# Splitting the recurrence's weights in order of need, and starting the router inside the second feed-forward

### What is the reference?

```python
# layer 0, second block: T = 4 steps, 1024 rows each
def step(c, xt):
    ft = sigmoid(xt @ wf.T + c @ uf.T + bf)
    it = sigmoid(xt @ wi.T + c @ ui.T + bi)
    gt = tanh(xt @ wc.T + c @ uc.T + bc)
    c = ft * c + it * gt
    return (c, None)
c_final, _ = scan(step, c0, x)
h = tanh(einsum('tbi,oi->tbo', x, wo) + c_final @ uo.T + bo)

# layer 1, second block: 4096 tokens, 8 experts
x_red = x @ w_red
wg_n = wg / maximum(norm(wg, axis=1, keepdims=True), 0.0001)
gates = softmax(x_red @ wg_n.T, axis=1)
scores, idx = max(gates, axis=1), argmax(gates, axis=1)
h = gelu(take_expert(x @ W1 + b1, idx))
o = take_expert(h @ W2 + b2, idx) * scores[:, None]

# around each block
h = layernorm(x) * (1 + cb) + sb
x = x + gb * block(h)
```

### Which lines change?

In `ffn`, the row of output biases has a semaphore of its own, awaited by VectorE ahead of `take_cu`. The weights are split in the order in which they are used: those of x for the three gates on VectorE ahead of the first normalization, those of c on GpSimd, the two output matrices last. h is split and awaited in two pieces (`k`). The second half's first group is normalized and transposed within the first half's last step, evacuated at the third output piece (`n == 2`) and split at the fourth.

In `mlp` of the second half, four groups' router statistics, two groups' normalized rows and the gate matrix are worked out; each finished group of `X` is stored to DRAM during the feed-forwards. In `moe`, the choice is taken in two halves, the first after the seventh group; row and tile one-hots are fp32r, the row one-hots are the stationary operand, and place and rest are summed apart, which leaves no transpose. The square root and reciprocal of the gate's norm become a power on GpSimd.

```diff
# ffn
-                sp.dma_start(bo[:], ...).then_inc(w_loaded, 16)
+                sp.dma_start(bo[:], ...).then_inc(bo_loaded, 16)
...
                 rstd(0)
-                pool.wait_ge(w_high, 2)
-                low_part(pool, w[:, 1, 4:8], c.w_ffn[:, 4:8], w[:, 0, 4:8]).then_inc(w_low_pool, 1)
+                pool.wait_ge(w_high, 3)
+                pool.wait_ge(h_low, KD)
+                low_part(pool, w[:, 1, C_PART], c.w_ffn[:, C_PART], w[:, 0, C_PART]).then_inc(w_low_pool, 1)
+                rstd(1)
+                pool.wait_ge(xhat_ready, 2)
+                low_part(pool, w[:, 1, 6:8], c.w_ffn[:, 6:8], w[:, 0, 6:8]).then_inc(w_low_pool, 1)
...
# ScalarE; X_PART, C_PART = slice(0, 6, 2), slice(1, 6, 2)
-                act.wait_ge(w_loaded, 32)
-                for n in range(2):
-                    act.copy(w[:, 0, 4 * n:4 * n + 4], c.w_ffn[:, 4 * n:4 * n + 4]).then_inc(w_high, 1)
+                act.wait_ge(w_loaded, 16)
+                for part in (X_PART, C_PART, slice(6, 8)):
+                    act.copy(w[:, 0, part], c.w_ffn[:, part]).then_inc(w_high, 1)
...
-                        if n == 5 and h + 1 < HALVES:
+                        if n == 2 and h + 1 < HALVES:
                             evacuate(h + 1, 0)
...
# TensorE
-                pe.wait_ge(w_loaded, 32)
+                pe.wait_ge(w_loaded, 16)
                 first_step()
                 transposes(0)
-                pe.wait_ge(w_low, 1)
-                pe.wait_ge(w_low_pool, 1)
                 for h in range(HALVES):
                     for b in range(B):
                         gates(h, b, 0)
-                        if b + 1 < B:
+                        if h * B + b + 1 < HALVES * B:
                             transposes(h * B + b + 1)
                         gates(h, b, 1)
...
-                        if n == 4 and h + 1 < HALVES:
-                            transposes((h + 1) * B)
...
# VectorE
                 def h_split(h, b):
-                    dve.wait_ge(hT_ready, h * 2 * B + 2 * b + 2)
-                    low_part(dve, hT[:, b, 1], h_in[:], hT[:, b, 0]).then_inc(h_low, 1)
+                    for k in range(KD):
+                        dve.wait_ge(hT_ready, h * 2 * B + 2 * b + k + 1)
+                        low_part(dve, hT[:, b, 1, k], h_in[:, k], hT[:, b, 0, k]).then_inc(h_low, 1)
...
-                layernorm(0)
+                look(0)
+                dve.wait_ge(w_high, 1)
+                low_part(dve, w[:, 1, X_PART], c.w_ffn[:, X_PART], w[:, 0, X_PART]).then_inc(w_low, 1)
+                normalize(0)
...
-                dve.wait_ge(w_high, 1)
-                low_part(dve, w[:, 1, 0:4], c.w_ffn[:, 0:4], w[:, 0, 0:4]).then_inc(w_low, 1)
                 h_split(0, 0)
                 for h in range(HALVES):
                     for b in range(B):
-                        if b + 1 < B:
+                        if h * B + b + 1 < HALVES * B:
                             layernorm(h * B + b + 1)
...
-                    if h + 1 < HALVES:
-                        layernorm((h + 1) * B)
...
-                        if n == 6 and h + 1 < HALVES:
+                        if n == 3 and h + 1 < HALVES:
                             h_split(h + 1, 0)

# mlp, second half
+LOOK = [(0, 1), (0, 3), (1, 0), (1, 7)]
+SHIFT = [(0, 7), (1, 1), (2, 0), (2, 4)]
+def router_look(c, dve, q):        # statistics of group q
+    for t in range(TJ):
+        last = dve.bn_stats(c.rt_stats[:, t, :], c.X[:, q * TJ + t, :])
+    ...
+    for t in range(TJ):
+        last = dve.bn_aggr(c.rt_mv[:, q % 4, t, :], c.rt_stats[:, t, :])
+def router_root(c, pool, q):       # eps, then power -1/2, on GpSimd
+def router_shift(c, dve, q):       # -mean * rstd
+def router_normalize(c, act, q):
+    act.wait_ge(c.shared("rt_shifted"), q + 1)
+    for t in range(TJ):
+        last = act.activation(c.rt_xhat[q % 2][:, t, :], c.X[:, q * TJ + t, :], ACT.Identity,
+                              bias=c.rt_shift[:, q % 4, t:t + 1], scale=c.rt_rs[:, q % 4, t:t + 1])
...
+            if h == 1:                        # ScalarE, behind the last step
+                for q in range(2):
+                    router_normalize(c, act, q)
...
+            def gate(m):                      # TensorE, last group's steps
+                if m == 0:
+                    pe.matmul(tp[0:GR, 0, 0:E_], ones, wsq, start=True, stop=True).then_inc(norm_ready, 1)
+                if m == 6:
+                    for k in range(KD):
+                        last = pe.matmul(tp[:, 1, k * E_:(k + 1) * E_], w_redT[:, k * P:(k + 1) * P], wgT,
+                                         start=True, stop=True)

# moe, router
-                    act.wait_ge(norm_ready, 1)
-                    act.activation(wsq[:], np_[0:GR, 0:E_], ACT.Sqrt).then_inc(sqrt_ready, 1)
-                    normalize(0)
-                    normalize(1)
+                    normalize(2)
...
                     for q in range(QS):
                         take_turned(q)
-                        if q + 2 < QS:
-                            normalize(q + 2)
-                    act.wait_ge(m_ready, 1)
-                    act.activation(W, W, ACT.Exp).then_inc(exp_ready, 1)
-                    act.wait_ge(score_ready, 1)
-                    act.wait_ge(x_stored, 16 * QS)
-                    for q in range(QS):
-                        ... scale rows by score, 4 per group
+                        if q + 3 < QS:
+                            normalize(q + 3)
+                        if q == 5:
+                            exponentials(0)
+                        if q == 6:
+                            gates(0)          # scale rows by score, 4 per group
+                    gates(1)
+                    gates(2)
+                    exponentials(1)
+                    for q in range(3, QS):
+                        gates(q)
+                    act.wait_ge(one_hot, 1)
+                    act.wait_ge(const_ready, 3)
+                    act.activation(place_in_tile[:, :, 0, :], in_tile, ACT.Copy, scale=place[:, 0:1]
+                                   ).then_inc(place_ready, 1)
...
                     for t in range(TILES):
                         if t % 8 == 0:
                             pe.wait_ge(in_row_ready, t // 8 + 1)
-                        last = pe.matmul(np_[0:NT, 0:P], in_tile[:, t, :], in_row[:, t // 8 % 2, t % 8, :],
+                        last = pe.matmul(np_[:, 0:2 * NT], in_row[:, t // 8, t % 8, :],
+                                         place_in_tile[:, t].rearrange("p a n -> p (a n)"),
                                          start=(t == 0), stop=(t == TILES - 1))
...
-                    pe.wait_ge(invs_ready, 1)
-                    pe.transpose(tp[:, 0, 0, 0:NT], invs[:], c.ident[0:NT, 0:NT]).then_inc(tokens_ready, 1)
...
# VectorE
                     for q in range(QS):
                         modulate(q)
-                        ... (q == 0: take the gate matrix) elif q + 1 < QS: shifts(q + 1)
-                        if q + 2 < QS:
-                            look(q + 2)
-                    dve.wait_ge(lp_ready, QS)
-                    ... the choice, 32 tiles at once
+                        if B <= q + 3 < QS:
+                            router_shift(c, dve, q + 3)
+                        if q + 4 < QS:
+                            router_look(c, dve, q + 4)
+                        if q == 6:
+                            choice(0)         # waits for the logits of groups 0 to 3
+                    choice(1)
...
                     for n in range(4):
-                        if n >= 2:
-                            dve.wait_ge(in_row_used, n - 1)
-                        dve.tensor_tensor(in_row[:, n % 2], row_of[:, 8 * n:8 * n + 8].unsqueeze(2)...
+                        dve.tensor_tensor(in_row[:, n], row_of[:, 8 * n:8 * n + 8].unsqueeze(2)...
```

More of the change, by code:

```diff
@@ L126, in lasting, with dram_rows @@
     c.rows1 = c.sb("rows1", [P, B, 6, DM])
+    c.rt_stats = c.sb("rt_stats", [P, TJ, 6])
+    c.rt_mv = c.sb("rt_mv", [P, 4, TJ, 2])
+    c.rt_ve = c.sb("rt_ve", [P, TJ])
+    c.rt_rs = c.sb("rt_rs", [P, 4, TJ])
+    c.rt_shift = c.sb("rt_shift", [P, 4, TJ])
+    c.w_gate = c.sb("w_gate", [P, KD, E_])
+    c.rt_xhat = [c.rows1[:, :, n, :] for n in range(2)]
+    c.row_dram = c.nc.dram_tensor("row_dram", (TILES * P, 3 * DM), F32, kind="Internal").ap()
+QS = 2 * B
+def dram_rows(c, q, part):
+    h, b = q // B, q % B
+    at = b * S + h * TJ * P
+    return c.row_dram[at:at + TJ * P, part * DM:(part + 1) * DM].rearrange("(t p) n -> p t n", p=P)
@@ L727, in gates @@
                 def gates(h, b, ch):
-                    pe.wait_ge(h_low, h * B + b + 1)
+                    if b == 0 and h == 0 and ch == 0:
+                        pe.wait_ge(w_low, 1)
+                    if b == 1 and h == 0 and ch == 0:
+                        pe.wait_ge(w_low_pool, 1)
                     if b:
@@ L1608, in mlp, with _ @@
     with nc.Block() as block:
+        @block.sync
```

(58 more changed lines are left out.)

242 lines of the change are left out of this document (111 added, 131 removed).

### What does the profiler show before the change?

The page is one execution under the profiler, slowest core; times in us unless marked ns, Lnnn a source line. Parts: engine busy times, 40 slices in busy tenths (PEclk is TensorE's granted clock), DMA queues, the critical chain, the costliest instruction groups (busy, mean ns, idle before and its releaser), DMA issues. The chain is left out here.

```text
span 1278.8 us, 24371 instructions
## 1 busy us (share of the span) xinstructions
PE 1053.4 (82%) x9655; PEld 913.6 (71%) x9656; DVE 808.6 (63%) x1476; ACT 669.4 (52%) x1095; POOL 379.0 (30%) x319
## 2 busy tenths in 40 slices
PE   6979996997993896776899788676689959399996
PEld 5658886996992475655799537565679949389996
DVE  6795674548648649975766605996754565645554
ACT  6563632533422556884554255788364535455552
POOL 1000001004004318990110131898000021045553
PEclk9989997998996997998899899899899965699998
DMA  8050002000000000011000000002000069444441
GB/s 284 1 139 1 1 1 103 1 1 1 2 1 1 1 9 27 28 44 37 1 1 2 1 0 14 28 27 76 1 1 1 1 205 355 145 144 133 138 137 47
DMA packets 45658, 68.42 MB, mean 54 GB/s; under 512 B 5793, under 2 KB 37298, under 8 KB 45428
## 3 DMA queue, kind: packets, MB, share of 16 engines
q1 hardware_dynamic: 39224, 45.39, 10.7%
q0 software_dynamic: 4992, 19.54, 4.9%
q10 hardware_dynamic: 1344, 2.11, 0.5%
HBM read 46.02 MB, written 17.73 MB: 50 GB/s over the span
## 5 line engine op out<-in xcount | busy, mean ns | idle before, releaser
L1200 ACT COPY at_area<-at_work 128x512 f32<-128x512 f32 (+1 forms) x120 | 81.3, 720 | 84.7 <-PE at_work L1308 36.8
L52 DVE TENSOR_TENSOR ml_rT<-ml_r_in,ml_rT 128x512 fp32r<-128x512 f32 x64 | 44.2, 690 | 73.7 <-ACT ml_r_in L1671 73.5
L1670 ACT ACTIVATE ml_rT<-ml_f,cols 128x512 fp32r<-128x512 f32 x64 | 44.3, 692 | 87.1 <-PE ml_f L47 87.1
L2293 PE MATMUL moe_up<-moe_hsT,moe_w_up 128*128 128x128 f32 x624 | 77.7, 279 | 0.0
L1348 PE MATMUL at_work<-l_k_room,at_area 32*32 32x128 f32 x2048 | 48.5, 295 | 31.7 <-DVE l_t_room L1507 29.4
L2293 PEld LDWEIGHTS moe_up<-moe_hsT,moe_w_up 128*128 128x128 f32 x624 | 74.5, 195 | 0.1
L2307 PE MATMUL moe_dn<-moe_w,moe_aT 128*128 x312 | 73.8, 380 | 0.0
L45 PE MATMUL ml_f<-ml_w,ml_rT 128*128 128x256 f32 x256 | 72.5, 283 | 0.0
L47 PE MATMUL ml_f<-ml_w,ml_rT 128*128 128x256 f32 x256 | 72.4, 283 | 0.0
L46 PE MATMUL ml_f<-ml_w,ml_rT 128*128 128x256 f32 x256 | 72.4, 283 | 0.0
L1308 PE MATMUL at_work<-w_qk,l_H 128*128 128x512 f32 x128 | 61.3, 635 | 10.9 <-ACT l_H L1196 10.9
(11 more groups left out here) (337 smaller groups left out, 3335.4 us busy)
## 6 DMA issues: line engine op xcount, KB each, us to landing
moe_w<-in_moe_w SPq DMA_DIRECT2D x16, 512.0 KB, 10.1
row_dram<-X SPq DMA_DIRECT2D x16, 512.0 KB, 5.2
l_k_room<-at_area SPq DMA_DIRECT2D x128, 32.0 KB, 1.8
row_dram<-moe_hrow SPq DMA_DIRECT2D x8, 512.0 KB, 7.7
X<-in_x SPq DMA_DIRECT2D x6, 512.0 KB, 9.6
rows<-mod_rows_dram SPq DMA_DIRECT2D x1, 3072.0 KB, 11.3
w_ffn<-in_w_ffn SPq DMA_DIRECT2D x1, 2048.0 KB, 15.7
l_k_room<-in_w SPq DMA_DIRECT2D x2, 1024.0 KB, 5.1
```

The lines of the kernel that those rows point to most:

```text
L1200: return act.copy(out, in_)
L1670: act.activation(rT[:, n % RING, 0, :], f1[:, n % 2, :], ACT.Relu, bias=c.cols[:, col:col + 1])
L2293: last = pe.matmul(up[:, j % 2, m, :], w_up[:, j % 2, k, m * P:(m + 1) * P], hsT[:, j % 2, k, :], start=(k == 0), stop=(k == KD - 1))
```

### How fast was the old version?

| | |
|---|---|
| timed runs | 1283.22 us (1282.67 to 1284.09) |
| profiled execution, its time | 1280.53 us |
| its span | 1278.8 us |
| TensorE matmuls busy | 1053.4 us, 82% |
| VectorE busy | 808.6 us, 63% |
| ScalarE busy | 669.4 us, 52% |
| GpSimd busy | 379.0 us, 30% |

### What happened to the run time?

The kernel now needs 1.1% less time.

The changed kernel takes 1268.95 us, the median of 4 runs (1268.27 to 1269.53), against 1283.65 us for the kernel before beside it (1282.67 to 1285.29): ratio 0.9888, with an interval of 0.9872 to 0.9903, so 14.7 us by the medians and 12.5 to 16.4 by the interval.

A forecast was written before the change was run, and what follows sets the result against it. The prediction took TensorE to carry the program for 82% of the span, with VectorE the limit between the halves. Savings of 5.5 + 3.5 + 10 - 0.5 = 18.5 us off 1283.2 gave 1264.5 us, range 1257 to 1271.

The forecast's parts named there:

- the largest term: Router: earlier first transposes, the groups' pace and the shorter inversion were together to save 10 us.
- the term for the middle of the recurrence: Between the recurrence's halves: the fifth normalization moves into slack and the split at the end moves up, -3.5 us.
- The first transposes: Router start: with statistics, gate and two normalized groups ready, only two modulating passes of some 1.2 us remain, -6 us.
- The groups' pace with the choice of an expert: Router's eight groups: TensorE's own pace as before, half the choice costing +1.5 before the eighth group and saving 1.2 behind.
- The inversion: Router: 64 passes of 9.77 us become 32 that closely follow four 1.23 us comparisons, -4.2 us.
- The start of the recurrence: Recurrence start: no wait for the bias row, three matrices split ahead of the normalization, first gates near 217, -5.5 us.
- The stores of X: Feed-forwards and router: stores of X move to idle queues and save nothing by themselves.
- The feed-forward: Feed-forward: TensorE's small gate products add some 0.5 us.
- The rival: Statistics and gate waits stretch the full feed-forward by 8 us, ScalarE delays the inversion by 12: 1285 us; slower, chance 0.02.

The follow-up runs named there:

- the router's part alone: The changed kernel with the function `ffn` of the kernel before, so the recurrence as before and the router's part kept: 1274.98 us, ratio 0.9923.
- the recurrence's part alone: The kernel before with the changed `ffn`, feed-forwards and router as before: 1279.02 us, ratio 0.9970.

### Why was the prediction right in its range, and where its terms missed?

The forecast was 1264.5 us (1257 to 1271), 18.5 us off: 5.5 at the start of the recurrence, 3.5 between its halves, 10 in the router, less 0.5 in the feed-forward. The time is 1268.95 us, ratio 0.9888 (0.9872 to 0.9903). The range holds it, the sign and the largest term are right, and the term for the middle of the recurrence is wrong.

- **Main cause: the router, 10.6 us of it, and in that the early groups.** From the feed-forward's last sum to the first gather it took 80.9 us and takes 70.3. With the router's part alone the kernel takes 1274.98 us (ratio 0.9923, 0.9900 to 0.9947); with the whole change but the four early groups' statistics and rows put back behind the barrier it takes 1278.63 (0.9960, 0.9941 to 0.9980), and its router is 7.1 us longer by the stages (feed-forward 2, at a lower granted clock over its first 15 us, 0.77 for 0.89, adds 1.6). So 7.1 of the 10.6 us are work that moved from behind the barrier to a feed-forward where VectorE and ScalarE had time for it.
- **The first transposes, forecast -6: measured -6.2** (9.71 to 3.55 us after the last sum). Only the two modulating operations of 1.2 us each are left ahead of them.
- **The groups' pace with the choice of an expert, forecast +0.3: measured -1.5** (47.0 to 45.5 us from the first transposes to the counts). The forecast took TensorE's own pace as unchanged; 1.2 us of this are also the early groups', since with them behind the barrier the stage takes 46.8.
- **The inversion, forecast -4.2: measured -2.9** (12.46 to 9.54 us). The forecast had the 32 products following four comparisons of 1.2 us "closely", ending with them. They take 0.22 us each, 7.02 in all at the lower clock level, so TensorE and not VectorE sets the end, and VectorE waits 2.47 us for the last.
- **The start of the recurrence, forecast -5.5: measured -6.3** (15.9 to 9.6 us from the first statistics to the first gate product). Splitting three matrices costs 1.72 us on VectorE and not the 3.8 estimated: the 5.01 us split that the estimate was scaled from stood beside one of 4.51 us on GpSimd, while the same operation alone takes 2.29 us elsewhere in the kernel before. That the forecast came close all the same is in part luck, as the split isn't last on the chain: the normalization behind it still waits 1.25 us for GpSimd's root. The first step, no longer held up by a load of 5.2 us, runs at the upper clock, 2.81 us in place of 5.28.
- **Between the halves, forecast -3.5: this is the step that failed.** It said that the normalization of the second half's first group, 4.6 us of VectorE, moves into slack. Between the halves only 1.2 us are won (28.3 to 27.1 us from the last state to the sixth group's transposes); TensorE's wait there grew from 5.11 to 6.10 us and now ends with VectorE's sums instead of the low parts. And the first half, forecast unchanged, takes 3.5 us more (67.4 to 70.9). There TensorE had been idle 0.28 us of 67.39; it has no slack to give. Its idle time is now 2.27 us: it waits 0.94 us for the second group's rows, whose root on GpSimd stands behind a weight split of 3.48 us, and 0.60 us for the moved group's rows; and the eight transposes of that group are 1.09 us of work where every microsecond counts. With that group put back between the halves the two stretches take 98.6 us together against 98.0, 98.7 with the recurrence's part alone, and 95.7 before. So moving it is worth about nothing (0 to 0.6 us), and the loss comes mostly with the rest of the new order, which begins the gates sooner and leaves splits to run beside them. Its size is 1.7 to 3 us in the first half: 70.4 us with the group put back, against 67.4 in the kernel before and 68.7 in the kernel that has the old recurrence and the new router. Of the 1.7 us 1.3 are idle time; no run changed the order of these jobs one by one, so which of them costs what is read from the trace and not shown by a run. In all the recurrence gives 4.5 us (195.9 to 191.4), not 9. With its part alone the kernel takes 1279.02 us, ratio 0.9970 (0.9957 to 0.9983), 3.8 us.
- **A tempting reading that fell.** The first pair of state updates takes 2.88 us where it took 0.88, beside a subtraction of 2.88 us on GpSimd. With that subtraction made later the pair takes 0.88 us again, and the stretch 70.7 us in place of 70.9, the kernel 1270.59 (0.9890, 0.9870 to 0.9910): the 2 us lay in slack.
- **The stores of X, forecast nothing: so it is by the stages.** With them back in the router's queue ScalarE waits 3.73 us for them, and every stage of the router is the changed kernel's to 0.02 us; the kernel takes 1271.13 us (0.9903, 0.9884 to 0.9923), an interval that overlaps that of the change.
- **The feed-forward, forecast +0.5: measured +1.0** (104.8 to 105.8 us). The statistics cost nothing: at one clock the block takes 107.3 us without them and 107.3 to 107.4 with them. What is left stands at the gate's products, 0.8 us of TensorE. The rival (8 us on the feed-forward and 12 on the inversion by VectorE's extra statistics, 1285 us) did not occur: VectorE was busy for 54.7 of the feed-forward's 104.8 us before and is for 62.0 of 105.8, so it took them in its gaps.

Recurrence -4.5, router -10.6 and feed-forward 2 +1.0 make -14.1. The other stages of the second layer come to +1.0 net (attention 1 +0.6, feed-forward 1 -1.5, attention 2 +1.8; the last two go with the granted clock, below), the mixer of layer 0, with no change of code, to +0.8, and the end to -0.3: -12.6, the difference of the two spans. The timed difference of 14.7 us is larger since the profiled execution of the kernel before was quicker than its timed ones (1280.53 against 1283.65). What is left open is why the first half of the recurrence has 1.1 us more of TensorE's busy time in one kernel with the old code than in the other, and the 0.4 us on top of it with the new order.

### What carries over to other kernels?

Work that stands behind a barrier ahead of TensorE's first product paid in full here when it moved to a stage where its engines have gaps (7.1 us won, nothing paid for the statistics), but TensorE work moved into a stretch where TensorE is 99% busy cost about its length there (1.1 us, as much as was won behind it), so both ends of a move have to be priced. When a start is made earlier, ask which later job of another engine it now overtakes: a root of a few numbers behind a 3.48 us split held up TensorE by 0.94 us. Before an operation that got longer is blamed, look whether TensorE waits behind it. And before a duration is scaled, look what ran beside it: the same split takes 2.29 us alone and 5.01 beside one on GpSimd.

### What did the runs show of the hardware that was not expected?

- **A full TensorE that stays at the lower clock.** In the router TensorE goes on at a granted clock of 0.50 through stretches in which it has no gap; one window of 5 us of the kernel before, one of the changed kernel (window, its us, then busy us and count of matmul, weight load, VectorE, ScalarE, GpSimd, granted clock, DMA share, GB/s):

```profile
1065.00:1070.00 5.00, 5.00 (x26) 5.00 (x25) 4.37 (x13) 3.36 (x8) 1.32 (x3) 0.50 1.09 386
```

```profile
1060.00:1065.00 5.00, 5.00 (x26) 5.00 (x25) 3.49 (x8) 3.10 (x5) 0.00 (x0) 0.50 1.08 376
```

The clock fell while TensorE stood idle around the barrier (7.1 us at one go after the change) and did not rise during these fully busy stretches, so the eight groups run at the lower clock with and without the change. Why it doesn't rise no run here tells.

- **Stages of one code take one of two lengths.** Feed-forward 1 takes 106.1 to 106.3 us or 104.7 to 104.8, and attention 2 takes 205.0 to 205.2 or 206.9 to 207.0, in eight kernels with the same code there. The longer goes with a lower granted clock: 0.97 for 0.98 over feed-forward 1, and in the last 43 us of attention 2 0.84 in the changed kernel for 0.89 in the kernel before. In all eight the kernels with the longer feed-forward 1 have the shorter attention 2.

```profile
887.00:930.00 43.00, 30.76 (x261) 26.40 (x258) 25.44 (x44) 17.57 (x29) 5.85 (x8) 0.89 0.09 28
```

```profile
884.00:927.00 43.00, 30.18 (x234) 25.75 (x235) 24.36 (x41) 15.86 (x26) 4.42 (x7) 0.84 0.09 28
```

So a difference under 2 us between two kernels is not the change's until its own stages show it.

- **VectorE's operation beside GpSimd's.** The first pair of state updates, 0.88 us alone, takes 2.88 us in the changed kernel; it starts 0.7 us behind GpSimd's subtraction of 2.88 us and ends 0.7 us behind it. The Trainium skill's page "SBUF — State Buffer" (section "🔬 SBUF: two separate sides") has an operation of VectorE with two inputs in SBUF and one of GpSimd that reads SBUF take turns at a shared pair of ports, each for its whole instruction; the trace agrees with it in size. The 128x2048 weight split fits too: 2.29 us alone, 5.01 beside GpSimd's of 4.51 us, which had begun 1.65 us earlier.
